# A feature row by broadcast DMA in place of a one-hot product on every third four-tile step, and four weight buffers for five

### What is the reference?

```python
h = jnp.concatenate([q1, q2], axis=1) @ w5 + b5        # 1024 x 300
f6 = h @ w6 + b6
iu, ju = jnp.triu_indices(E, k=1)                      # 44850 pairs
g = (v @ v.T)[iu, ju]
cross = h[:, iu] * h[:, ju] * g
f7 = cross @ w7 + b7                                   # w7 is 44850 x 300
out8 = jnp.concatenate([f6, f7], axis=1) @ w8 + b8
return jnp.einsum('bu,bku->bk', out8, label_embedding) # 1024 x 200 x 300 labels
```

### Which lines change?

Each sample tile's transposed h already goes to memory (`rows_out`), as the source of the windows. The change stores it with the feature as the first axis, so that one feature of neighbouring tiles is one piece of memory. With four tiles active, from the end of the first tile (step 355) on, the step numbers divisible by three whose block is a window block are in `SENT`: about 80 steps. For these ScalarE's queue issues a DMA that reads the feature's row with a partition stride of 0 into all 128 partitions of one of three buffers `sent`, in one transfer for each run of neighbouring tiles, 7 steps ahead of the step at which the product is issued. VectorE then reads `sent` in place of the PSUM bank, and TensorE has no one-hot product in that step. The w7 buffers go from five to four, and with them the distance at which w7 is loaded. The diff:

```diff
--- before.py
+++ after.py
@@ -59,7 +59,7 @@
 LEFT_AHEAD = 5
 LA = max(AHEAD.values())
 NS = 4
-WS, HS = 5, 3
+WS, HS = 4, 3
 GAP = 9

 ZK = 5
@@ -218,6 +218,31 @@
         BUNCH.append([])
     BUNCH[-1].append(s_)
     BUNCH_OF.append(len(BUNCH) - 1)
+
+
+NB, SEND_AHEAD = 3, 7
+SENT = [s_ for s_ in range(END[0], NSTEP) if len(active(s_)) == NS and tile_of(s_)[1] == "window" and s_ % 3 == 0]
+SPREAD_COUNT = [sum(a not in SENT for a in range(s_ + 1)) for s_ in range(NSTEP)]
+PE_BUNCH = [b for b in range(len(BUNCH)) if BUNCH[b][0] not in SENT]
+PE_NUMBER = {b: n for n, b in enumerate(PE_BUNCH)}
+
+
+def tile_runs(s):
+
+    out_ = []
+    for n, t in enumerate(active(s)):
+        if out_ and out_[-1][1] + out_[-1][2] == t:
+            out_[-1][2] += 1
+        else:
+            out_.append([n, t, 1])
+    return out_
+
+
+
+SENT_COUNT, by_buffer_ = {}, [0] * NB
+for n_, s_ in enumerate(SENT):
+    by_buffer_[n_ % NB] += len(tile_runs(s_))
+    SENT_COUNT[s_] = by_buffer_[n_ % NB]


 ISSUE, MADE_AT = [], {}
@@ -426,6 +451,7 @@
         wins = sb("wins", [P, NS, 2 * GROUPS, P])
         w7 = sb("w7", [P, WS, 2, EMB])
         full = sb("full", [P, NF * NS * P])
+        sent = sb("sent", [P, NB, NS * P])
         bsel = sb("bsel", [P, 2, NS * P])
         bt1 = sb("bt1", [P, HID1 // P])
         bt2 = sb("bt2", [P, HID2 // P])
@@ -497,6 +523,7 @@
         w7_in = [sem(f"w7_in{g}") for g in range(WS)]
         le_in = [sem(f"le_in{g}") for g in range(ZR)]
         dense_in = sem("dense_in")
+        sent_in = [sem(f"sent_in{n}") for n in range(NB)]
         h_out = [sem(f"h_out{t}") for t in range(BT)]
         win_in = [sem(f"win_in{t}") for t in range(BT)]
         y_out = [sem(f"y_out{n}") for n in range(2)]
@@ -547,7 +574,7 @@
             return slice((FULL_AT[p] + n) * P, (FULL_AT[p] + n + m) * P)


-        rows_out = nc.dram_tensor("rows_out", (BT, EMB + P, P), f32).ap()
+        rows_out = nc.dram_tensor("rows_out", (EMB + P, BT, P), f32).ap()

         block = ctx.enter_context(nc.Block())

@@ -761,7 +788,10 @@

             def products(p):
                 c, kind, m = tile_of(p)
-                dve.wait_ge(spread_i, BUNCH[BUNCH_OF[p]][-1] + 1)
+                if p in SENT:
+                    dve.wait_ge(sent_in[SENT.index(p) % NB], 16 * SENT_COUNT[p])
+                else:
+                    dve.wait_ge(spread_i, SPREAD_COUNT[BUNCH[BUNCH_OF[p]][-1]])
                 if FULL_FREE[p] is not None:
                     if is_split(FULL_FREE[p]):
                         dve.wait_ge(low, split_steps(FULL_FREE[p]))
@@ -778,14 +808,18 @@
                     dve.wait_ge(unit_ev, UNIT["left", p, 0] + 1)
                     n = len(active(p))
                     last = nc.vector.scalar_tensor_tensor(
-                        full[:, ring(p, 0, n)], ps[:, ABANK + BUNCH_OF[p] % 2, shared(p, 0, n)],
+                        full[:, ring(p, 0, n)], ps[:, ABANK + PE_NUMBER[BUNCH_OF[p]] % 2, shared(p, 0, n)],
                         gate[:, p % KT:p % KT + 1], bsel[:, left_count(p) % 2, cols(0, n)], ALU.mult, ALU.mult)
                 else:
                     g = c + GROUPS * split_index(m)[0]
                     for n, at, w in runs(p):
+                        if p in SENT:
+                            along = sent[:, SENT.index(p) % NB, cols(n, w)]
+                        else:
+                            along = ps[:, ABANK + PE_NUMBER[BUNCH_OF[p]] % 2, shared(p, n, w)]
                         last = nc.vector.scalar_tensor_tensor(
                             full[:, ring(p, n, w)].rearrange("p (t b) -> p t b", b=P),
-                            ps[:, ABANK + BUNCH_OF[p] % 2, shared(p, n, w)].rearrange("p (t b) -> p t b", b=P),
+                            along.rearrange("p (t b) -> p t b", b=P),
                             gate[:, p % KT:p % KT + 1], wins[:, at, g, :], ALU.mult, ALU.mult)
                 last.then_inc(product, 1)

@@ -957,9 +991,9 @@
                 last.then_inc(unit_ev, 1)
                 if j == 3 and t > 0:
                     act.wait_ge(unit_ev, UNIT["tail", t, 3] + 1)
-                    act.dma_start(rows_out[t, 0:EMB, :].rearrange("(c p) b -> p c b", p=CH), hT).then_inc(h_out[t], 16)
-                    act.dma_start(rows_out[t, EMB:EMB + CH, :], hT[:, 0, :]).then_inc(h_out[t], 16)
-                    act.dma_start(rows_out[t, EMB + CH:EMB + P, :], hT[0:P - CH, 1, :]).then_inc(h_out[t], 16)
+                    act.dma_start(rows_out[0:EMB, t, :].rearrange("(c p) b -> p c b", p=CH), hT).then_inc(h_out[t], 16)
+                    act.dma_start(rows_out[EMB:EMB + CH, t, :], hT[:, 0, :]).then_inc(h_out[t], 16)
+                    act.dma_start(rows_out[EMB + CH:EMB + P, t, :], hT[0:P - CH, 1, :]).then_inc(h_out[t], 16)

             def high_half(t):

@@ -974,7 +1008,7 @@
             def join_unit(t, j):
                 act.wait_ge(unit_mm, UNIT["join", t, j] + 1)
                 if j == 0 and BEFORE[t] is not None:
-                    act.wait_ge(spread_i, END[BEFORE[t]])
+                    act.wait_ge(spread_i, SPREAD_COUNT[END[BEFORE[t]] - 1])
                     act.wait_ge(product, END[BEFORE[t]])
                 slot = SLOT[t]
                 blocks = ps[:, MISC, :].rearrange("p (c b) -> p c b", b=P)
@@ -991,8 +1025,8 @@
                 last.then_inc(unit_ev, 1)
                 if j == 0 and t > 0:
                     act.wait_ge(h_out[t], 48)
-                    src = rows_out[t, BLK:BLK + P, :]
-                    act.dma_start(wins[:, slot, :, :], bass.AP(src.tensor, src.offset, [[P, P], [BLK * P, 2 * GROUPS], [1, P]])
+                    src = rows_out[BLK:BLK + P, t, :]
+                    act.dma_start(wins[:, slot, :, :], bass.AP(src.tensor, src.offset, [[BT * P, P], [BLK * BT * P, 2 * GROUPS], [1, P]])
                                   ).then_inc(win_in[t], 16)

             def fin_unit(t):
@@ -1027,6 +1061,18 @@
                     fin_unit(t)
                 else:
                     top_unit(t, j)
+
+            def send_rows(p):
+
+                m = SENT.index(p)
+                if m >= NB:
+                    act.wait_ge(product, SENT[m - NB] + 1)
+                c, kind, w = tile_of(p)
+                row = feature(c, *split_index(w))
+                for n, t, k in tile_runs(p):
+                    src = rows_out[row, t:t + k, :]
+                    act.dma_start(sent[:, m % NB, cols(n, k)], bass.AP(src.tensor, src.offset, [[0, P], [1, k * P]])
+                                  ).then_inc(sent_in[m % NB], 16)

             def left_rows(p):

@@ -1092,6 +1138,9 @@
             for s in range(-LA, LOOPS):
                 for p in LEFT_AT.get(s, ()):
                     left_rows(p)
+                for p in MADE_AT.get(s + SEND_AHEAD, ()):
+                    if p in SENT:
+                        send_rows(p)
                 for p in MADE_AT.get(s, ()):
                     if is_split(p):
                         high_part(p)
@@ -1278,10 +1327,11 @@
                 else:
                     col = pick[:, m:m + 1]
                     lhs = bass.AP(col.tensor, col.offset, [col.ap[0], [0, P]])
-                if BUNCH_OF[p] >= 2:
-                    pe.wait_ge(product, BUNCH[BUNCH_OF[p] - 2][-1] + 1)
+                turn = PE_NUMBER[BUNCH_OF[p]]
+                if turn >= 2:
+                    pe.wait_ge(product, BUNCH[PE_BUNCH[turn - 2]][-1] + 1)
                 for n, at, w in runs(p):
-                    last = nc.tensor.matmul(ps[:, ABANK + BUNCH_OF[p] % 2, shared(p, n, w)]
+                    last = nc.tensor.matmul(ps[:, ABANK + turn % 2, shared(p, n, w)]
                                             .rearrange("p (t b) -> p t b", b=P), lhs, hT2[:, at, c, :], start=True, stop=True)
                 last.then_inc(spread_i, 1)

@@ -1334,7 +1384,8 @@
                 for p in LEFT_AT.get(s, ()):
                     left_features(p)
                 for p in MADE_AT.get(s, ()):
-                    features(p)
+                    if p not in SENT:
+                        features(p)
                 if 0 <= s < NSTEP:
                     add(s)
                 for key in UNITS_OF.get(s, ()):
```

### Where does the old version spend its time?

How to read it: one execution, slowest core, us unless ns; L and a number is a source line. 1 busy time by engine, 2 the same in 40 slices (tenths; PEclk the granted TensorE clock), 3 DMA queues, 4 the chain that set the end, 5 groups by cost and what they waited for, 6 DMA issues and landing times.

```text
span 1949.8 us, 34825 instructions
## 1 busy us (share of the span) xinstructions
PE 1748.4 (90%) x10320; PEld 1465.5 (75%) x10320; DVE 1637.5 (84%) x6277; ACT 925.4 (47%) x2490; POOL 1265.2 (65%) x1111
## 2 busy tenths in 40 slices
PE   0487899899999999999999999999999999997762
PEld 0264566566666699999999999999999998665551
DVE  5568788787887348995599879979999999999897
ACT  3446657655675355555555555555555552000120
POOL 6755576665764188899799989998989993000000
PEclk9788899999999999999999999999999999999875
DMA  6666677675655248994389849877988889999996
GB/s 184 175 215 216 198 225 197 184 210 157 187 166 153 66 129 280 306 310 150 93 293 305 293 139 311 305 235 261 303 278 261 278 267 327 402 384 403 401 394 248
DMA packets 156088, 482.01 MB, mean 247 GB/s; under 512 B 22276, under 2 KB 34528, under 8 KB 155771
## 3 DMA queue, kind: packets, MB, share of 16 engines
q1 hardware_dynamic: 124392, 412.20, 61.5%
q0 software_dynamic: 19200, 61.47, 11.3%
q10 hardware_dynamic: 12306, 6.12, 1.1%
HBM read 478.16 MB, written 1.54 MB: 246 GB/s over the span
## 4 chain that ended last, share of the span: by engine, by line
PE 70%; DVE 14%; issue 6%; ACT 4%; DMA 4%; POOL 3%; SPq 0%; ACTq 0%; DVEq 0%
PE ps L1305 23%; PE ps L1316 17%; PE ps L1309 12%; PE ps L1284 8%; DVE le L807 6%; DVE full L786 3%; PE ps L1145 3%; POOL x L640 2%; DMA w<-in_w 2%; DVE junkv L680 2%; PE ps L1178 2%; PE ps L1246 2%; PE ps L1266 1%; DMA le<-in_le 1%; ACT pm L923 1%
## 5 line engine op out<-in xcount | busy, mean ns | idle before, releaser
L650 POOL TENSOR_TENSOR crossL<-full,crossH 128x512 fp32r<-128x512 f32 (+1 forms) x528 | 643.6, 1236 | 146.7 <-ACT crossH L1047 140.7
L807 DVE SCALAR_TENSOR_TENSOR le<-le,ps 128x300 f32<-128x300 f32 x1600 | 654.0, 464 | 3.7 <-DMA le<-in_le 3.7
L786 DVE SCALAR_TENSOR_TENSOR full<-ps,gate,wins 128x512 f32<-128x512 f32 (+3 forms) x924 | 497.9, 562 | 180.8 <-PE ps L1284 178.9
L1316 PE MATMUL ps<-w,full 128*128 128x300 f32 x1896 | 559.2, 430 | 20.9 <-DMA w<-in_w 20.6
L1305 PE MATMUL ps<-w7H,crossH 128*128 128x300 f32 x1892 | 538.1, 302 | 0.5 <-DVE w7L L795 0.5
L1305 PE MATMUL ps<-w7L,crossH 128*128 128x300 f32 x1892 | 533.8, 300 | 0.0
L1047 ACT ACTIVATE crossH<-full 128x512 fp32r<-128x512 f32 (+1 forms) x528 | 310.3, 588 | 420.2 <-DVE full L786 345.5
L640 POOL DMA_INDIRECT x<-in_table,idx x400 | 393.3, 983 | 121.4 <-issue 115.5
L1316 PEld LDWEIGHTS ps<-w,full 128*128 128x128 f32 x1896 | 349.1, 195 | 126.7 <-DMA w<-in_w 31.5
L1305 PEld LDWEIGHTS ps<-w7L,crossH 128*128 128x128 f32 x1892 | 356.6, 188 | 13.2
L1305 PEld LDWEIGHTS ps<-w7H,crossH 128*128 128x128 f32 x1892 | 356.0, 188 | 6.1 <-DVE w7L L795 3.0
(11 more groups left out here) (99 smaller groups left out, 977.5 us busy)
## 6 DMA issues: line engine op xcount, KB each, us to landing
le<-in_le SPq DMA_DIRECT2D x320, 750.0 KB, 4.9
w<-in_w SPq DMA_DIRECT2D x521, 300.0 KB, 4.8
x<-in_table,idx POOLq DMA_INDIRECT x400, 3.6
wins<-rows_out ACTq DMA_DIRECT2D x7, 640.0 KB, 4.5
stage<-in_pick SPq DMA_DIRECT2D x1, 1502.0 KB, 6.4
w<-in_w SPq DMA_DIRECT2D x2, 703.1 KB
rows_out<-qT ACTq DMA_DIRECT2D x7, 150.0 KB
h<-in_vi SPq DMA_DIRECT2D x1, 710.0 KB, 5.1
```

Of the source, the lines that this page charges most:

```text
L650: nc.gpsimd.tensor_tensor(crossL[:, p % NH, 0:n], full[:, ring(p, 0, len(active(p)))], crossH[:, p % NH, 0:n].bitcast(f32), ALU.subtract). ...
L786: last = nc.vector.scalar_tensor_tensor(full[:, ring(p, n, w)].rearrange("p (t b) -> p t b", b=P), ps[:, ABANK + BUNCH_OF[p] % 2, shared(p ...
L807: last = nc.vector.scalar_tensor_tensor(le[:, c % ZR, k % ZK, :], le[:, c % ZR, k % ZK, :], 1.0, ps[:, OUT_BANK[t], 0:EMB], ALU.mult, ALU. ...
L1316: last = nc.tensor.matmul(ps[:, ACC + SLOT[t], 0:EMB], full[:, ring(s, n, 1)], w7[:, m % WS, k, :], start=(s == JOIN[t]), stop=(s == END[t ...
```

### What were the times without the change?

| | us |
|---|---|
| median of 3 runs | 1947.3 (1946.55 to 1951.13) |
| the profiled execution, its own time | 1951.67 |
| its span in the trace | 1949.8 |
| TensorE busy (products) | 1748.4, 90% |
| VectorE busy | 1637.5, 84% |
| GpSimd busy | 1265.2, 65% |
| ScalarE busy | 925.4, 47% |
| HBM read | 478.16 MB |

### What was expected?

It took TensorE as full in four-tile steps, with VectorE and GpSimd nearly full too. Sum: 1947.3 - 19 (one-hot products) + 10 (waits) + 1 (broadcasts) + 2 (four weight buffers) = 1941.3, about 1941 us, range 1924 to 1962.

### What happened to the run time?

Run time went up by 2.5%.

The changed kernel took 1997.5 us (median of 4 runs, 1994.24 to 2001.67) against 1949.2 us for the kernel before in the same rounds: a ratio of 1.0252, 95% interval 1.0234 to 1.0269. It is 48 us slower. The profiled execution took 2001.67 us with a span of 1999.9.

A forecast was written before the change was run, and what follows sets the result against it.

The forecast's parts named there:

- At most 19 us of TensorE's time go, and some 10 of them are lost to waits.: Four-tile steps: about 80 one-hot products of 0.24 us leave TensorE, at most 19 us; waits there take back some 10.
- A product with two SBUF operands costs about 0.3 us more, 24 us in all on VectorE.: Changed steps: VectorE's product, 0.74 us from PSUM, slows beside GpSimd by about 0.3 us, 24 us in all.
- GpSimd pays about 0.2 us for each, 16 us in all.: Changed steps: GpSimd's crossL slows beside VectorE's SBUF reads by about 0.2 us each, 16 us in all.
- The waits this makes come to some 10 us.: Dense stretches: TensorE outruns VectorE and GpSimd and waits there for some 10 us of the 19 saved.
- Four weight buffers cost 2 us, late in the kernel.: Between 1700 and 1800 us, DMA at 1.01: a fifth less prefetch may cost 2 us; little early.
- The broadcasts cost about 1 us.: Over 550 us: 21 MB lift the DMA share from 0.91 to about 1.0, delaying label and weight loads, say 1 us.
- The slower end that the prediction named: GpSimd delays every sent product to 1.8 us, or broadcasts starve weight loads: about 1965 us; chance of slower 0.30.

### Why was the prediction wrong?

The forecast was 1941 us, slightly faster; measured were 1997.5 us against 1949.2. The step that failed is the one that let only some 10 us of waits through to the end: they came to about 50. The main cause is that the VectorE product of the 82 changed steps reads both its tensors from SBUF while GpSimd reads SBUF too. The product took 1345 ns instead of 742, in an engine that had no time to spare. Moving this one operand from PSUM to SBUF, with nothing broadcast and five weight buffers, took the kernel from 1941.7 to 1979.9 us, 38 us of the 48.

- **"At most 19 us of TensorE's time go, and some 10 of them are lost to waits."** Close, but only for a kernel without the second SBUF operand. With the one-hot products gone and the operand still in PSUM, the kernel gained 6.5 us of the 19, so 12.5 us were lost to waits already. Between 1050 and 1100 us, where VectorE was busy for 50.00 of 50 us, no step was won (26.0 against 26.2). From step 511 to 579, beside label scores, 21 products fewer gained 0.7 us; from step 450 to 481, without label scores, 10 fewer gained 1.8 us.
- **"A product with two SBUF operands costs about 0.3 us more, 24 us in all on VectorE."** The direction was right and the size half of the measured one: 0.60 us each (1345 - 742), 82 x 0.60 = 49 us. The estimate scaled by the median of VectorE's weight operation (1084 ns) over its minimum (770 ns). But the price is no factor on VectorE's own length. It is the wait for the rest of the GpSimd instruction that runs when the product starts: 71 of the 82 products started with at least 0.2 us of one to go, and each ended 0.55 us after it, whether it had taken 0.77 or 2.02 us. How much is left depends on where the product falls, so another operation's median is a poor measure. The Trainium skill has this wait in "SBUF — State Buffer", section "Who interferes with whom": a VectorE instruction with two SBUF inputs and a GpSimd instruction that reads SBUF need the same read interface, and the one that comes second blocks until the first is over. The trace agrees: a product started at 1277.52, 0.18 us after a GpSimd instruction of 1.47 us, and took 1.84 us, and the GpSimd instruction after it took 1.75 us instead of 1.29.
- **"GpSimd pays about 0.2 us for each, 16 us in all."** Too low. The two instructions it was read from took 3.09 us in place of 2 x 1.29, which is 0.25 us for each of the two and 0.5 us for the meeting. With the operand moved from PSUM to SBUF alone GpSimd was busy for 30 us more (1298.2 against 1268.2).
- **"The waits this makes come to some 10 us."** This is the step that failed. The waits came to about 50 us: the kernel without the one-hot products, with the operand in SBUF and nothing broadcast, took 1979.9 us, where 1948.2 less the 19 us would be 1929. The sum set VectorE's 24 us and GpSimd's 16 us against slack that did not exist. Between 1050 and 1100 us VectorE was at 50.00 of 50 us, and the prediction itself called it an engine without slack. What is added there goes nearly whole to the end. With 46 us more on VectorE in these products (82 x 1301 ns against 82 x 742) the kernel became 38.2 us slower, about four fifths of it. The chain between 1050 and 1100 us, all TensorE before, is VectorE and issue in the changed kernel. The granted clock was 1.00 in the mean from 732 to 1453 us before and from 727 to 1485 us after, so it has next to no part in it.
- **"Four weight buffers cost 2 us, late in the kernel."** Mis-sized, and not only late. Alone they cost 15.5 us (1964.3 us), on top of the rest 13.6. In the profiled executions about 9 us of this fall late in the kernel, where one or two tiles are active, and the rest in the stage of the change. The loss goes over the common in-order queue: a label load that waits for VectorE to free its buffer holds the weight loads behind it. With the label loads issued two steps later and four buffers kept, ScalarE's wait for weights fell from 129.3 to 4.1 us and the kernel from 1997.5 to 1981.4 us. That the label loads are the cause is shown with all the changes in; for four buffers alone it was not tried.
- **"The broadcasts cost about 1 us."** Right in kind: 4.0 us between medians with five weight buffers, with intervals that overlap. The share of the transfers between 1050 and 1100 us is 0.84 without the broadcasts and 0.95 with them. In the changed kernel, with four buffers, it stayed at 0.91 as in the kernel before.
- The slower end that the prediction named, GpSimd delaying every such product to 1.8 us or late weight loads, points the right way: both happened, though the mean was 1.34 us. Its 1965 us add a further 0.3 us per product, and 0.3 + 0.3 is what was measured. They are too low since of the first 0.3 us and of GpSimd's share only 10 us stood in the sum, and since the late weights had 2 us in it.

Open is how the 38 us divide between VectorE's longer products and GpSimd's longer instructions (GpSimd was busy for 30 us more with the operand in SBUF), as each makes the other longer. In the changed kernel TensorE's own waits for the low part of the weights named VectorE for 23.9 us and GpSimd for 12.9 us.

### What carries over to other kernels?

Taking work from the busiest engine gained almost nothing where a second one was busy all the time in the same stretch (0.7 us for 21 products of 0.24 us): look at the busy time of every engine inside the stretch, and price the change by what it adds to the runner-up. Moving an operand of a VectorE instruction from PSUM to SBUF is not free if the other tensor is in SBUF too and GpSimd is busy: here the wait was up to 1.3 us, about one whole GpSimd instruction, 0.6 us in the mean, and GpSimd waited as well. Before a prefetch distance is cut, look at what else stands in the same queue and whose buffer it waits for.

### What did the runs show of the hardware?

A scalar_tensor_tensor of 128x512 took 742 ns from PSUM and SBUF, and 741 ns at best from SBUF twice, but 1345 ns in the mean (up to 2021) while GpSimd was busy for 45 of 50 us. With GpSimd's low part cut down to one tile, so that it was busy for 26 of 50 us, it was 768 ns between 1000 and 1480 us and 877 ns over all 82 such products. In the changed kernel 71 of these products met a running GpSimd instruction with at least 0.2 us to go, and all 71 ended 0.55 us after it. The label scores, with one operand in SBUF and one in PSUM, kept their time beside the same GpSimd work (460 ns in the mean after, 464 before). The broadcasts read each feature row 128 times with a partition stride of 0, 256 KB when all four tiles were neighbours; they landed in 6.0 us in the median, against 6.1 us for a label load of 750 KB between 1000 and 1500 us. A label load took 4.7 us (median of all) in the kernel with two SBUF operands and no broadcasts, and 6.1 us with them and five weight buffers.
